# A vision-transformer tower on eight cores: first loads in six parts, last rows in two halves, split images cut on GpSimd, another merge order

## The edit

`IMG_PARTS` becomes a list: weights and image 0 come in six parts instead of three, images 1 and 2 in two. The new `MERGE` starts with the loads of images 0 and 1 (`Q2`) where it started with the loads of `tok_rows` and `pos` (`S`), and is different in the rest as well. The high half of a cut image is made by `nc.gpsimd.tensor_copy`, where it was an ACT.Identity activation of ScalarE. The last fc2 step of a large pair signals twice, after its first two token tiles and at its end, and the two adds of "out" wait for one signal each.

```diff
--- before.py
+++ after.py
@@ -19,7 +19,7 @@
 PAIRS = B // 2
 SET_OF = "ssll"
 HC = HID // 128
-IMG_PARTS = 3
+IMG_PARTS = [6, 2, 2]
 STREAMED = 3
 BACKS = 4
 KEEP_CH = [D, D // 2, D // 3]
@@ -321,7 +321,7 @@
     if what == "part":
         return {"part_ready": 1}
     if what in ("res", "fc2"):
-        return {"fc2_done": 1}
+        return {"fc2_done": 2 if (what, n, branches(p)) == ("fc2", HC - 1, 1) else 1}
     if what == "out":
         return {"out_made": 2, "out_done": 2 * 16} if branches(p) == 3 else {"rows_made": 2, "rows_done": 2 * 16}
     if what == "qk":
@@ -357,14 +357,14 @@
 
 
 MERGE = """
-S R Q3 A2 R A4 Q T S2 A E R2 Q A S E2 A2 E2 T A3 S Q2 E T I E R E R A3 I S I E2 I2 T A3 E3 A B A2 B A2 B I B A2 B Q A2 S
...
+Q2 S R2 Q A2 Q S A4 T S A S R Q R E A S E Q E A2 E T S Q A E A S R A E I T E I R2 A Q S E A I A E2 T I A I R A2 E A E B
...
 """
 
 
@@ -579,7 +579,7 @@
         psum = ctx.enter_context(nc.psum_tensor("psum", [128, BANKS, 512], f32))
 
         sem = {n: ctx.enter_context(nc.semaphore(n)) for n in sorted(plan.end)}
-        part_in = [[ctx.enter_context(nc.semaphore(f"part_in{b}{k}")) for k in range(IMG_PARTS)] for b in range(STREAMED)]
+        part_in = [[ctx.enter_context(nc.semaphore(f"part_in{b}{k}")) for k in range(IMG_PARTS[b])] for b in range(STREAMED)]
         ident_in = ctx.enter_context(nc.semaphore("ident_in"))
         row_made = ctx.enter_context(nc.semaphore("row_made"))
         stacks_clear = ctx.enter_context(nc.semaphore("stacks_clear"))
@@ -658,7 +658,7 @@
                 nc.vector.tensor_tensor(pos[:, :, :], tok_rows, pos[:, :, :], ALU.add).then_inc(sem["setup_done"], 1)
             if task == "tok_r":
 
-                for k in range(IMG_PARTS):
+                for k in range(IMG_PARTS[0]):
                     v.wait_ge(part_in[0][k], 2 * 16)
                 link(nc.vector.tensor_copy(w_fc2_l[:, 0, :, :], w_tok[:, :, :]))
                 nc.vector.tensor_tensor(w_fc2_l[:, 1, :, :], w_tok[:, :, :], w_fc2_l[:, 0, :, :].bitcast(f32), ALU.subtract)\
@@ -807,8 +807,8 @@
                 setup_sync(sp, step)
             if what == "img" and 2 * p + n < STREAMED:
                 b = 2 * p + n
-                for k in range(IMG_PARTS):
-                    part = slice(k * DC // IMG_PARTS, (k + 1) * DC // IMG_PARTS)
+                for k in range(IMG_PARTS[b]):
+                    part = slice(k * DC // IMG_PARTS[b], (k + 1) * DC // IMG_PARTS[b])
                     if b == 0:
                         sp.dma_start(w_tok[:, part, :], I["w_tok"][:, part, :]).then_inc(part_in[b][k], 16)
                     else:
@@ -879,6 +879,8 @@
                     ins = nc.tensor.matmul(psum[0:T, t + tt // 2, tt % 2 * D:tt % 2 * D + D], hid_l[:, m % 3, a, tt * T:(tt + 1) * T],
                                            w_fc2_l[:, k, m, :], start=m == 0 and j == 0 and tt % 2 == 0, stop=m == HC - 1,
                                            skip_group_check=True)
+                if (m, tt) == (HC - 1, 1):
+                    ins.then_inc(sem["fc2_done"], 1)
             return ins
 
         def wait_hid(eng, step):
@@ -912,15 +914,15 @@
                     ins.then_inc(sem["tok_made"], 1)
                 elif u == 0:
 
-                    per = DC // IMG_PARTS
-                    for k in range(IMG_PARTS):
+                    per = DC // IMG_PARTS[b]
+                    for k in range(IMG_PARTS[b]):
                         pe.wait_ge(part_in[b][k], 2 * 16 if b == 0 else 16)
                         for i in range(2):
                             for c in range(k * per, (k + 1) * per):
                                 ins = nc.tensor.matmul(psum[0:T, t, i * D:(i + 1) * D], img[b][:, c, i * T:(i + 1) * T],
                                                        w_tok[:, c, :], start=i == 0 and c == 0, stop=c == DC - 1,
                                                        skip_group_check=True)
-                            if k == IMG_PARTS - 1:
+                            if k == IMG_PARTS[b] - 1:
                                 ins.then_inc(sem["tok_made"], 1)
             if what == "xT":
                 if p == 0 and n == 0:
@@ -1042,16 +1044,9 @@
             if x in "lw":
                 return
             if what == "img" and (p, n) == (0, 0):
-                for k in range(IMG_PARTS):
-                    part = slice(k * DC // IMG_PARTS, (k + 1) * DC // IMG_PARTS)
+                for k in range(IMG_PARTS[0]):
+                    part = slice(k * DC // IMG_PARTS[0], (k + 1) * DC // IMG_PARTS[0])
                     act.dma_start(img[0][:, part, :], I["x"][0, :, part, :]).then_inc(part_in[0][k], 16)
-            if what == "cut":
-                b = 2 * p + n
-                act.wait_ge(sem[f"img_in{b % IMG_SLOTS}"], plan.upto(f"img_in{b % IMG_SLOTS}", (p, "a", "img", n)))
-                if b >= STREAMED + 2:
-
-                    act.wait_ge(sem["tok_made"], plan.upto("tok_made", (p - 1, "a", "tok", 2 * n + 1)))
-                nc.scalar.activation(img_high[b % 2][:, :, :], img[b % IMG_SLOTS][:, :, :], ACT.Identity).then_inc(sem["cut_high"], 1)
             if what == "xT" and n == 3:
 
                 t = wait_full(act, step)
@@ -1164,6 +1159,13 @@
             if x in "lw":
                 return
             hp, yp = h[p], y[p]
+            if what == "cut":
+                b = 2 * p + n
+                pool.wait_ge(sem[f"img_in{b % IMG_SLOTS}"], plan.upto(f"img_in{b % IMG_SLOTS}", (p, "a", "img", n)))
+                if b >= STREAMED + 2:
+
+                    pool.wait_ge(sem["tok_made"], plan.upto("tok_made", (p - 1, "a", "tok", 2 * n + 1)))
+                nc.gpsimd.tensor_copy(img_high[b % 2][:, :, :], img[b % IMG_SLOTS][:, :, :]).then_inc(sem["cut_high"], 1)
             if what == "stats" and n % 2:
 
                 pool.wait_ge(sem["var_ready"], plan.upto("var_ready", step))
@@ -1379,9 +1381,9 @@
             if what == "out" and branches(p) == 1:
 
                 t = bank(step)
-                v.wait_ge(sem["fc2_done"], plan.upto("fc2_done", (p, "b", "fc2", HC - 1)))
                 v.wait_ge(sem["f_ready"], plan.upto("f_ready", (p, "b", "sum", 0)))
                 for i in range(2):
+                    v.wait_ge(sem["fc2_done"], plan.upto("fc2_done", (p, "b", "fc2", HC - 1), i + 1))
                     at = yp[0:T, 2 * i:2 * i + 2, :]
                     nc.vector.tensor_tensor(at, psum[0:T, t + i, 0:2 * D].rearrange("p (u n) -> p u n", u=2), at, ALU.add)\
                         .then_inc(sem["rows_made"], 1)
```

More of the change, by code:

```diff
@@ L359 @@
 MERGE = """
-S R Q3 A2 R A4 Q T S2 A E R2 Q A S E2 A2 E2 T A3 S Q2 E T I E R E R A3 I S I E2 I2 T A3 E3 A B A2 B A2 B I B A2 B Q A2 S
[L361 to L367, removed]
+Q2 S R2 Q A2 Q S A4 T S A S R Q R E A S E Q E A2 E T S Q A E A S R A E I T E I R2 A Q S E A I A E2 T I A I R A2 E A E B
+A I A B2 A2 R B A2 B R B A2 E B I B2 M A E A3 I E I2 E A2 M T E3 A2 E F E2 F A F E2 F A E2 F E2 A I3 F2 I A F2 A2 M I E3
+A3 I3 E M3 I2 A E2 J I2 J2 I A D I D J I D M2 E D3 E A2 E I S J I J D E I S J A2 D J2 A D A2 E I E D I M2 C3 A D A M D
+A2 M2 A I2 E M E M R M C A2 C2 A2 E3 I2 E C R C2 M3 I A4 I M N M I N M N H M E H M H N M H N M2 I H N E2 A2 M I2 N H2 N
+E H A H E2 N A E H2 E I H I A G3 E5 A M A G M3 I2 M2 A I E2 G E2 G M A M2 A G2 A G A2 M I2 A L2 A2 I M L2 A L E I A E A
+E2 L I2 L I L I L E I E L M2 L M K3 I L I3 A I E M3 K A I2 K I2 E A2 K2 E2 K2 A M2 I2 A M P E P A E P A P A P M A3 P I
+A4 I P M P M A M3 A I E A O3 I E A M2 A M2 P A2 P3 E3 I E2 M I E8 I2 O M2 O E O M2 E2 O3 I E2 M E2 M2 E I M E5 M2 E I2
+E2 M3 E I3 E I M I M I8 M3 E I4 M5 I M I M13
 """
```

## The program it belongs to

```python
p = x.reshape(n, 3, 14, 16, 14, 16).transpose(0, 2, 4, 1, 3, 5).reshape(n, 196, 768)
h = concat([class_token, einsum('npd,hd->nph', p, W) + b], axis=1) + pos_embed   # 64 x 197 x 192
# attention a: 12 heads of 16, weights relu(1 + qk + qk**2 / 2), divided by their sum
h = h + attn_a(layernorm(h))
# block b on hb = layernorm(h): images 0..31 "large", 32..63 "small"
# small: sum over i of gumbel[i] * branch with HEADS/(i+1) heads and D/(i+1) channels
y = hb + softmax_attn_b(ln(hb) * g1 + b1)
y = y + fc2(gelu(fc1(ln(y) * g2 + b2)))
return h + y
```

## Where the time went without the edit

| | |
|---|---|
| median of 2 runs | 280.04 us (279.51 to 280.56) |
| profiled execution's own time | 278.49 us |
| its span, slowest core (the eight: 270.8 to 276.7) | 276.7 us |
| TensorE matmul busy | 253.4 us (92%) |
| TensorE weight load busy | 202.9 us (73%) |
| VectorE busy | 209.4 us (76%) |
| ScalarE busy | 193.3 us (70%) |
| GpSimd busy | 65.1 us (24%) |
| longest TensorE wait (for `w_tok`) | 8.5 us |
| TensorE waits for ScalarE, listed | 0.7 and 0.5 us |
| mean granted clock, dies 0 and 1 | 0.998 and 0.986 |

### One profiled run, no edit

How to read it: one execution, slowest core, us unless ns; L and a number is a source line. 1 busy time by engine, 2 the same in 40 slices (tenths; PEclk the granted TensorE clock), 3 DMA queues, 4 the chain that set the end, 5 groups by cost and what they waited for, 6 DMA issues and landing times.

```text
span 276.7 us, 7278 instructions; the slowest of 8 cores (270.8 to 276.7 us)
## 1 busy us (share of the span) xinstructions
PE 253.4 (92%) x2768; PEld 202.9 (73%) x2768; DVE 209.4 (76%) x515; ACT 193.3 (70%) x335; POOL 65.1 (24%) x54
## 2 busy tenths in 40 slices
PE   0798998999989999999999999899997989999993
PEld 0798995788679676886776877676574865769993
DVE  6077874457697898797899699998389985697844
ACT  1015496738965969896789799996789879945720
POOL 9005320120550213600390406700400001202100
PEclk9999998599999999999999999999999999999998
DMA  6877585181057703077620045000821000000012
GB/s 150 253 188 204 146 218 196 38 220 35 2 136 184 213 3 117 4 193 164 176 89 3 2 115 152 4 3 9 202 59 44 6 2 2 2 0 2 0 46 89
DMA packets 11344, 25.41 MB, mean 92 GB/s; under 512 B 3111, under 2 KB 6446, under 8 KB 11310
## 3 DMA queue, kind: packets, MB, share of 16 engines
q1 hardware_dynamic: 10878, 24.33, 33.0%
q10 hardware_dynamic: 432, 0.61, 1.0%
HBM read 9.02 MB, written 1.22 MB: 37 GB/s over the span
## 4 chain that ended last, share of the span: by engine, by line
PE 61%; DVE 17%; ACT 6%; issue 5%; DMA 5%; SPq 4%; POOL 1%; DVEq 0%; ACTq 0%; POOLq 0%
PE psum L714 38%; DVE neg_max L1327 6%; PE psum L879 5%; PE psum L1003 4%; PE psum L920 3%; SPq L850 3%; PE psum L909 3%; ACT probs L1122 3%; DMA w_tok<-in_w_tok 2%; PE psum L864 2%; DMA k_st_b<-qk_hi_b 1%; PE psum L736 1%; DVE xT L1315 1%; PE psum L939 1%; DVE xT L1299 1%
## 5 line engine op out<-in xcount | busy, mean ns | idle before, releaser
L1122 ACT ACTIVATE probs<-psum 99x792 f32<-99x792 f32 x96 | 74.3, 831 | 10.5 <-PE psum L714 10.0
L1327 DVE TENSOR_REDUCE neg_max<-psum 99x4 f32<-99x788 f32 x48 | 45.1, 972 | 4.9 <-PE psum L714 4.6
L1172 POOL TENSOR_TENSOR rstd_b<-ve_b,neg_half 99x8 f32<-99x8 f32 (+1 forms) x8 | 10.7, 1343 | 125.0 <-DVE ve_b L1278 125.0
L1144 ACT ACTIVATE hid<-psum,bias_fc 128x396 f32<-128x396 f32 x48 | 26.4, 592 | 15.4 <-PE psum L714 13.8
L714 PE MATMUL psum<-probs,vt_a 99*32 99x198 f32 (+1 forms) x384 | 22.6, 360 | 0.1
L920 PE MATMUL psum<-w_tok,img 128*99 128x192 f32 x72 | 13.5, 354 | 8.5 <-DMA w_tok<-in_w_tok 8.5
L714 PE MATMUL psum<-k_st_b,q_st_b 63*99 63x198 f32 x192 | 18.0, 275 | 3.0 <-DVE neg_max L1327 1.0
L714 PE MATMUL psum<-probs,vt_b 99*32 99x198 f32 (+1 forms) x384 | 20.2, 335 | 0.0
L920 PEld LDWEIGHTS psum<-w_tok,img 128*99 128x99 f32 x72 | 12.9, 184 | 8.8 <-DMA w_tok<-in_w_tok 8.5
L909 PE MATMUL psum<-w_fc_l,img_high 128*99 128x192 f32 x120 | 18.7, 269 | 0.0
L714 PE MATMUL psum<-q_st_a,k_st_a 64*99 64x198 f32 x192 | 17.4, 291 | 1.1 <-DVE qk_lo_a L1320 1.0
(11 more groups left out here) (145 smaller groups left out, 599.8 us busy)
## 6 DMA issues: line engine op xcount, KB each, us to landing
img<-in_x SPq DMA_DIRECT2D x10, 297.0 KB, 4.3
q_st_a<-qk_hi_a SPq DMA_DIRECT2D x16, 148.5 KB, 2.9
k_st_a<-qk_hi_a SPq DMA_DIRECT2D x16, 148.5 KB, 3.1
q_st_b<-qk_hi_b SPq DMA_DIRECT2D x16, 148.5 KB, 2.8
k_st_b<-qk_hi_b SPq DMA_DIRECT2D x16, 148.5 KB, 3.1
img<-in_x SPq DMA_DIRECT2D x6, 198.0 KB, 7.3
q_st_a<-qk_lo_a SPq DMA_DIRECT2D x8, 148.5 KB, 3.1
k_st_a<-qk_lo_a SPq DMA_DIRECT2D x8, 148.5 KB, 3.0
```

The costliest lines, as they stand in the source:

```text
L1122: nc.scalar.activation(probs[0:T, 2 * (w % 2) + n % 2, :, :], psum[0:T, t:t + 2, 0:TP], func, bias=bias)\
L1144: ins = nc.scalar.activation(hid[:, k, :], psum[:, t, 0:TP], ACT.Gelu, bias=bias_fc1[:, n % 6:n % 6 + 1])
L1172: nc.gpsimd.tensor_tensor(rstd[k][:, first:2, :], ve[k][:, first:2, :], neg_half[:, 4 * first:8].rearrange("p (a b) -> p a b", b=4), ALU.p ...
L1327: nc.vector.tensor_reduce(dst, src, AX.X, ALU.max, negate=True).then_inc(sem[f"bank_read{t}"], 1)
```

## Timing with the edit

New time over old: 1.0132, so slower.

The changed kernel takes 280.82 us (median of 43 runs, 278.77 to 301.07) where the kernel before takes 279.29 us (median of 42 runs). The ratio is 1.0132, with a 95% interval from 1.0108 to 1.0155: slower by 1.3%, where 276.3 us was forecast. (The ratio compares undisturbed runs alone, and so is larger than that of the medians.)

A forecast was written before the change was run, and what follows sets the result against it. The prediction took the kernel as bound by input DMA where the change acts first, with TensorE busy 253.4 of 276.7 us afterwards. Start, cut with order, and end: 280.0 - 2.9 - 0.3 - 0.5 = 276.3 us, range 272.8 to 279.6.

The forecast's parts named there:

- the cut: Split images' high-half copy moved from ScalarE to GpSimd: 1.5 to 2.8 us per copy, net gain 0.3 us with new order.
- The strongest way to a slower time: GpSimd copies near 3 us hold up the second pair's work; TensorE waits 4 us or more beyond the gain, ending at 282 us.
- The step on the start: First loads: weights lead, in smaller parts; TensorE starts at 5.0 to 5.5 us instead of 8.52, saving 2.9 us.
- The step on the end: After the last matmul: the first of two adds starts while the last twelve matmuls run, saving 0.5 us.

## Looking back

### Why the prediction was wrong

The forecast was 276.3 us, a gain of 3.7 us; the kernel became 1.3% slower (ratio 1.0132, 1.0108 to 1.0155).

**The main cause.** GpSimd takes its instructions in order, and in both orders the copy of a split image's high half stands behind the reciprocal root of the layer norm. The root waits for statistics that are ready at 18.4 to 20.0 us. In the mean of the cores the copy began at 20.2 us, where ScalarE, which does not wait for the root, began it at 17.2 us in the same order. In the slowest core VectorE, in order too, stood 2.3 us before the low half, TensorE 3.15 us before the first split matmul, and once more some 2 us near 36 us. With nothing but the first and third copy moved ahead of the root in GpSimd's queue, the ratio fell from 1.0132 to 1.0005; with ScalarE making the copies, to 1.0024. In the old order of steps the same copies on GpSimd gave 1.0129 and on ScalarE 0.9962. So it is, for the most part, the place in the queue: 1.1 to 1.3% of the time in the new order, 1.7% in the old one.

**The step that failed: the cut.** The prediction estimated 1.5 to 2.8 us for a copy and put down a net gain of 0.3 us for the move to GpSimd and the new order together. Measured was a loss of 1.1 to 1.3% (3 to 3.5 us) for the copies alone. A copy took 1.17 us, no more than ScalarE's 1.19 us, but for one of the five, which took 2.3 us in every core. The prediction noted that GpSimd was busy for only 24% of the span and supposed that the order could place the copies early. It did not ask what stood in front of each of them. The strongest way to a slower time that it named, copies that hold up what comes behind them and so bring TensorE waits of 4 us or more, was near the right one: TensorE stood 4.2 to 5.2 us of the 20 us from 20 to 40 us, against 0.1 to 1.4 us before. But its condition, copies of near 3 us, did not hold, and was not needed.

**The step on the start: right in its cause, wrong in its reach.** The prediction said that TensorE would start at 5.0 to 5.5 us and that nearly all of it would reach the end. TensorE started at 3.3 to 4.0 us, against 6.7 to 8.8 us before, 4.1 us earlier in the mean of the cores. The last of the fp32 products, though, ended only 2.5 us earlier (19.3 against 21.9 us): they waited for parts, and the first eight took about twice as long each as the later ones (0.36 and 0.17 us in the slowest core). And the first matmul of a split image came 0.9 us later than before (22.8 against 21.9 us). What comes next on TensorE waits for the landing of image 3, the copy, the low half and the layer norm, and these follow their own chain. Putting the load of pos first again made the start 2.4 us later and the kernel 0.9% faster. With the parts and the halves alone, in the old order and on ScalarE, TensorE started 1.8 us earlier, the ratio was 0.9962 (0.9914 to 1.0009), and the span at full clock (estimated by a line through span and granted clock of all cores) was 1.5 us shorter, of which the end has about 0.5. So the 2.9 us put down for the start were worth about 1.0 us in that order.

**The step on the end: right in its size.** Half a microsecond was forecast. The adds ended 1.06 us after the last matmul before and 0.59 us after it now. The first add has the last six matmuls to run beside, not the last twelve as the prediction had it.

**What the prediction left out: the clock.** It held TensorE's clock to be the same. Over the cores of the runs compared, the mean granted clock was 0.991 before and 0.973 after, and on the fitted line the changed kernel at full clock takes 271.9 us, the kernel before 271.8 us. By this estimate the early start and the gaps cancel each other, and the loss of 2.9 us in the mean core's span comes with stretches at 0.50 of the full clock (1.2 GHz instead of 2.4). In the profiled execution of the changed kernel half of this time, about 8 us in the mean of a core, lay between 20 and 43 us, behind the gaps of the front: in the slowest core, behind the gap at 20.5 to 23.6 us, the clock was 0.50 from 24 to 26 us, and with the copies ahead of the root all eight cores kept 1.00 from 20 to 40 us. The other half, again about 8 us, against 2 us before, lay between 170 and 225 us and comes from the late steps of the new order: with ScalarE's copies and the new order throughout, the mean clock was 0.980 and the ratio 1.0024; with the old order from 158 us on, 0.992 and 0.9868 (0.9800 to 0.9937), at about the same span at full clock (268.9 and 269.1 us). The Trainium skill, in "TensorE: Matmul & The Clock Gate", Part 1, says that a gate passes only some of the clock's pulses, depending on how busy the engine has been; the two levels in the rows, 1.00 and 0.50, agree.

So two things turned a gain into a loss: copies behind a root, which the sum had as a small gain, and late steps that bring the clock down, which it did not have. Late steps alone did not make the kernel slower than before (1.0024 with ScalarE's copies), while the copies behind the root did so in either order. The kernel without both, with early parts, halves and the front of the new order, took 0.9868 of the time before, at 279.3 us some 275.6 us. That this is close to the forecast for the whole change is in part luck: the start was worth less than the 2.9 us of the sum, and the front of the new order more than what the sum had for it (with ScalarE's copies the span at full clock was 268.9 us in the new order and 270.3 us in the old one). That the late fall of the clock is caused by the thin stretches in front of it was only read from the rows and not tested by itself; the kernel before had an equally thin stretch near 210 us in one core, at a clock of 1.00.

### What to carry to other kernels

Before work is moved to an engine that is mostly idle, look at what stands in front of it in that engine's queue, and when that is released: here two copies of 1.2 us that stood behind a wait cost the kernel some 3 us, since each engine further down the chain waited in its turn. An earlier start is worth only what the next wait lets through (4.1 us at the start were 2.5 us at the end of the first products and nothing at the next one); follow the chain past the first product to the next input before counting it. And compare the granted clock of all cores, not busy shares alone: two orders with about the same span at full clock differed by 1.0% in their medians and 1.6% in their ratios to the kernel before.

### What the runs showed of the hardware

GpSimd's root on 99x4 elements took 1.02 us while VectorE was idle (at 19.96 us in the changed kernel), and 2.03 and 2.21 us where VectorE was just computing the low half from two SBUF inputs (at 19.07 us with ScalarE's copies, at 19.25 us with GpSimd's moved ahead). The Trainium skill, "SBUF — State Buffer", section "SBUF: two separate sides", states that VectorE with two SBUF inputs and a GpSimd instruction that reads SBUF shut each other out for the length of an instruction, first come first served. The rows agree: the low half ran from 18.83 to 20.22 us, and the root, issued at 19.07, ended at 21.10, 0.88 us after it. The kernel before has the same: low half until 21.69 us, root from 20.54 to 22.57 us. Even so the arrangement with this collision is the better one, as xn was made at 21.33 us there and at 23.66 us without it.

A GpSimd copy of 128x1188 from fp32 to fp32r took 1.17 us in four of five cases and 2.3 us in one, in every core of the changed kernel. The shorter ones were as fast as ScalarE's (1.19 us), where its fill of 128x2376 had taken 2.07 us.
